# Stores cut at multiples of 4,096 bytes of a partition, in a grouped convolution block on eight cores

## The edit

Stores are no longer cut at chunks and half chunks (6,272 bytes of each partition), but at multiples of 4,096 bytes of a partition of `x_sb`: 23 stores of 2,048 float32 of each partition (8,192 bytes, 1,024 KB in all) and then three of 1,024 (4,096 bytes, 512 KB). A store may cover parts of two chunks and waits for the last block that it touches. `out` in DRAM holds the stores one after the other, and the host puts the pieces together from there. The steps of `LEVELLING` move to store numbers that lie at about the same bytes.

```diff
-LEVELLING = [(range(16, 19), 4), (range(19, 24), 3), (range(24, 32), 2)]
...
-def store_parts(c):
-
-    return [(0, KC // 2), (KC // 2, KC)] if pixels(c) == 2 * HALF else [(0, KC)]
-
-
-STORES = [(c, lo, hi) for c in range(N_CHUNKS) for lo, hi in store_parts(c)]
+PAGE = 1024
+STORE_ENDS = [PAGE * n for n in list(range(2, 47, 2)) + [47, 48, 49]]
+STORES = list(zip([0] + STORE_ENDS, STORE_ENDS))
+LEVELLING = [(range(12, 14), 4), (range(14, 18), 3), (range(18, len(STORE_ENDS)), 2)]
+
+
+def blocks_until(end):
+
+    return next(c * KC + k + 1 for c in range(N_CHUNKS) for k in range(KC) if place(c) + (k + 1) * pixels(c) >= end)
...
             def store(n):
-                c, lo, hi = STORES[n]
-                if c == N_CHUNKS - 1:
-                    sp.wait_ge(last_out_ready, hi)
-                else:
-                    sp.wait_ge(out_ready, c * KC + hi)
-                sp.dma_start(dram_part(out, c, lo, hi), on_chip(c, lo, hi)).then_inc(stored[n], 16)
+                lo, hi = STORES[n]
+                blocks, by_act = blocks_until(hi), (N_CHUNKS - 1) * KC
+                sp.wait_ge(out_ready, min(blocks, by_act))
+                if blocks > by_act:
+                    sp.wait_ge(last_out_ready, blocks - by_act)
+                rows = out[P * lo:P * hi].rearrange("(p f) -> p f", p=P)
+                sp.dma_start(rows, x_sb[:, lo:hi]).then_inc(stored[n], 16)
```

More of the change, by code:

```diff
@@ L193, in dram @@
             return buf[first_pixel(c) * C:(first_pixel(c) + pixels(c)) * C].rearrange("(p f) -> p f", p=P)
-        def dram_part(buf, c, lo, hi):
-            first = first_pixel(c) * C + lo * P * pixels(c)
-            return buf[first:first + (hi - lo) * P * pixels(c)].rearrange("(p f) -> p f", p=P)
         def on_chip(c, lo=0, hi=KC):
@@ L554 @@
         flat = np.asarray(result.results[core]["out"]).reshape(-1)
+        rows = np.concatenate([flat[P * lo:P * hi].reshape(P, hi - lo) for lo, hi in STORES], axis=1)
         for c in range(N_CHUNKS):
-            part = flat[first_pixel(c) * C:(first_pixel(c) + pixels(c)) * C]
-            for lo, hi in store_parts(c):
-                piece = part[lo * P * pixels(c):hi * P * pixels(c)].reshape(P, hi - lo, pixels(c))
-                images[core, first_pixel(c):first_pixel(c) + pixels(c), lo:hi] = piece.transpose(2, 1, 0)
+            piece = rows[:, place(c):place(c) + KC * pixels(c)].reshape(P, KC, pixels(c))
+            images[core, first_pixel(c):first_pixel(c) + pixels(c)] = piece.transpose(2, 1, 0)
     return images.reshape(IMAGES, H, W, C)
```

## What the kernel has to compute

```python
h = group_conv1x1(x, w1, b1)              # 512 channels to 128, 8 groups
h = relu(bn(h, bn1))
h = channel_shuffle(h, 8)
h = bn(bn(depthwise3x3(h, dw_w, dw_b), bn2), bn3)
h = bn(group_conv1x1(h, w2, b2), bn4)     # 128 channels to 512, 8 groups
return relu(x + h)                        # x: (32, 56, 56, 512) float32
```

## Baseline

| | before |
|---|---|
| median of 3 runs | 156.41 us |
| profiled execution, its own time | 156.05 us |
| its span (slowest core; the eight: 153.5 to 154.8) | 154.8 us |
| VectorE / TensorE / ScalarE busy | 132.0 / 127.6 / 127.0 us |
| HBM read / written | 25.81 / 25.69 MB |
| mean rate over the span | 333 GB/s |
| packets of the load and store queue, share of 16 engines' span | 96.0% |
| stores: count, KB each, median from issue to landing | 32, 784.0 KB, 9.1 us |
| loads: count, KB each | 14 of 1568.0 KB and 4 of 784.0 KB |
| last start of VectorE's maximum on the last chunk (L452), 0.57 us long | 146.3 us |

### Profiler output for the unedited kernel

How to read it: one execution, slowest core, us unless ns; L and a number is a source line. 1 busy time by engine, 2 the same in 40 slices (tenths; PEclk the granted TensorE clock), 3 DMA queues, 4 the chain that set the end, 5 groups by cost and what they waited for, 6 DMA issues and landing times.

```text
span 154.8 us, 1719 instructions; the slowest of 8 cores (153.5 to 154.8 us)
## 1 busy us (share of the span) xinstructions
PE 127.6 (82%) x528; PEld 53.6 (35%) x528; DVE 132.0 (85%) x172; ACT 127.0 (82%) x172; POOL 8.0 (5%) x30
## 2 busy tenths in 40 slices
PE   6261778889999999999999998999995959799700
PEld 2010242323433443434444433344442425353200
DVE  0066989999999999999999999999999999996500
ACT  3024088999999999999999999999999898999500
POOL 4058200000000000000000000000000000000000
PEclk9999999999999999999999999999999999999985
DMA  3999999999999999999999999999999999879997
GB/s 99 248 316 314 334 321 324 357 335 331 342 326 360 334 347 337 338 350 321 350 366 417 358 341 348 353 347 336 352 350 348 335 374 349 301 321 360 359 366 269
DMA packets 7353, 51.61 MB, mean 333 GB/s; under 512 B 816, under 2 KB 944, under 8 KB 5552
## 3 DMA queue, kind: packets, MB, share of 16 engines
q1 hardware_dynamic: 7200, 51.38, 96.0%
q10 hardware_dynamic: 144, 0.12, 0.3%
HBM read 25.81 MB, written 25.69 MB: 333 GB/s over the span
## 4 chain that ended last, share of the span: by engine, by line
DVE 58%; issue 16%; DMA 9%; PE 6%; ACT 4%; SPq 1%; DVEq 0%
DVE s_sb L416 55%; DMA x_sb<-x 9%; PE ps L485 4%; DVE s_sb L404 2%; PE ps L472 2%; ACT x_sb L347 1%; ACT ps L341 1%; ACT s_sb L331 1%; ACT r_sb L320 1%; SPq L233 1%; DVE x_sb L452 0%; DVEq L423 0%
## 5 line engine op out<-in xcount | busy, mean ns | idle before, releaser
L416 DVE SCALAR_TENSOR_TENSOR s_sb<-r_sb,const_sb,s_sb 128x770 f32<-128x770 f32 (+7 forms) x144 | 123.2, 920 | 2.2 <-ACT s_sb L331 0.5
L485 PE MATMUL ps<-s_sb,w_sb 128*128 128x392 f32 x256 | 96.7, 512 | 9.0 <-DVE s_sb L416 5.1
L485 PEld LDWEIGHTS ps<-s_sb,w_sb 128*128 128x128 f32 x256 | 44.4, 189 | 61.4 <-ACT ps L341 22.9
L341 ACT ACTIVATE ps<-x_sb,work_sb 128x784 f32<-128x784 f32 (+1 forms) x72 | 64.7, 901 | 0.0
L347 ACT ACTIVATE x_sb<-ps 128x784 f32<-128x784 f32 (+1 forms) x68 | 53.7, 818 | 2.0 <-PE ps L485 1.9
L472 PE MATMUL ps<-x_sb,const_sb 128*32 128x392 f32 x256 | 27.5, 544 | 8.3 <-DMA x_sb<-x 5.2
L320 ACT ACTIVATE r_sb<-ps,work_sb 128x784 f32<-128x784 f32 (+1 forms) x18 | 17.6, 977 | 9.1 <-PE ps L472 6.5
L472 PEld LDWEIGHTS ps<-x_sb,const_sb 128*32 128x32 f32 x256 | 6.7, 114 | 26.3 <-issue 13.9
L331 ACT ACTIVATE s_sb<-r_sb,work_sb,const_sb 128x784 f32<-128x784 f32 (+1 forms) x11 | 11.4, 1037 | 0.1
L376 DVE TENSOR_SCALAR sq_in<-const_sb 128x7 f32<-128x7 f32 x1 | 0.2, 170 | 8.0 <-DMA const_sb<-consts 8.0
L404 DVE TENSOR_SCALAR s_sb<-r_sb,const_sb,work_sb 128x784 f32<-128x784 f32 (+1 forms) x7 | 4.4, 626 | 1.5 <-POOL work_sb L293 1.5
(11 more groups left out here) (29 smaller groups left out, 6.3 us busy)
## 6 DMA issues: line engine op xcount, KB each, us to landing
out<-x_sb SPq DMA_DIRECT2D x32, 784.0 KB, 9.1
x_sb<-x SPq DMA_DIRECT2D x14, 1568.0 KB, 42.0
x_sb<-x SPq DMA_DIRECT2D x4, 784.0 KB, 29.3
const_sb<-consts ACTq DMA_DIRECT2D x1, 117.5 KB, 7.2
```

Of the source, the lines that this page charges most:

```text
L341: nc.scalar.activation(pair(t), by_bank(on_chip(c, k, k + 1)), ACT.Identity, bias=bias4[:, k:k + 1]).then_inc(seeded, 1)
L416: nc.vector.scalar_tensor_tensor(dst, rows(r_rows(lo + dr, hi + dr), dc), tap_column(dr, dc), dst, ALU.mult, ALU.add).then_inc(done, 1)
L485: last = nc.tensor.matmul(bank(t, h), w2_sb[:, k * P:(k + 1) * P], s_rows(top, top + HALF_ROWS), start=False, stop=True, skip_group_check= ...
```

## Expected

The prediction took the transfers, not the engines, to bound the kernel where the change acts. Its terms summed as 156.4 - 0.4 (hollow) - 0.1 (last store) - 0.3 (rows) = 155.6 us, range 154.3 to 156.9 us.

## Measured

The edit hardly moved the run time (+0.3%).

The changed kernel takes 157.16 us (median of 14 runs, 156.49 to 157.44) against 156.59 us of the kernel before on the same chips (14 runs). The ratio is 1.003 with a 95% interval of 1.0018 to 1.0042: slower by 0.3 to 0.7 us. The profiled execution has a span of 155.2 us, against 154.8 us before.

The account below looks back on a forecast made before the run.

Parts of the forecast that it names:

- The transfers, not the engines, set the end: Whole store phase: the 25.69 MB written set the end, about 73.6 us at 349 GB/s, whatever their cuts.
- the hollow at the step from three to two open stores: At 134 to 138 us the rate fell to 256 GB/s, costing 1.1 us; 0.4 us expected back.
- A third more bytes in flight: Open stores hold 1,024 KB, not 784, softening the step to two open; no shortage to cure after the hollow.
- the smaller last store: At the very end, a last store of 512 KB against 784 gives perhaps 0.1 us.
- 0.3 us from rows of 8,192 bytes at multiples of 4,096: In all stores, such rows may beat rows of 6,272 bytes; assumed 0.4% of 73.6 us, shown by no row.
- The rival: Stores' long rows meet in memory, moving at the loads' 341 GB/s: 1.7 us more; slower by over 0.2%, chance 0.23.

Follow-up runs that it names:

- the repeated change: The changed kernel unaltered, run again on the chip of the other experiments against the kernel before: 156.12 us, ratio 1.0023 (1.0011 to 1.0035).

## Afterwards

### Why the prediction was wrong

The main cause of the measured 0.3% is how much the open stores hold in the last quarter of the writing: until the last few stores two of 1,024 KB are open there, and two of 784 KB were before. With large stores up to three quarters of the bytes and 832 KB stores after that, the kernel took 0.9995 of the time before (0.9983 to 1.0007), so the loss was gone. With the old stores first and 1,024 KB stores in the last quarter it took 1.0019 (1.0008 to 1.0031), against 1.0023 (1.0011 to 1.0035) for the whole change on the same chip. With the old stores throughout and three of them open to the end, where two were, it took 1.0052 (1.0036 to 1.0068).

The forecast was 155.6 us, 0.8 us faster than 156.41 us; the kernel got slower, to 157.16 us, against 156.59 us of the kernel before beside it (so 0.2 us of the distance are not the change). Its steps:

- *The transfers, not the engines, set the end.* This held: the sync queue waited 60.5 us for earlier stores and 0.3 us for a block, and the time follows the stores in every experiment.
- *0.4 us of the hollow at the step from three to two open stores come back.* They did: 306 GB/s from 130 to 138 us became 325 on the slowest cores, which is 152 KB or 0.4 us. But 100 KB of them were lost again by 150 us, as the kernel before moved 365 and 351 GB/s where the changed one moved 358 and 340.
- *A third more bytes in flight helps at that step, and costs nothing after it; the smaller last store gains 0.1 us.* This is the step that failed. It saw no shortage to cure after the hollow, as the rate was 376 GB/s there, and so put the price of the larger open stores at nothing without a reason; at the end it looked only at the size of the very last store. The runs show a price in its place: the repeated change ended 0.34 us later in the mean of the runs, of which the mean core makes up 0.24 us (0.08 to 0.38), and with the large stores kept out of the last quarter nothing of it was left. In the profile of the slowest cores it shows as a stretch of 143 GB/s from 150 to 152 us, where 370 was moved before. Against 370 these are 2 x 227 = 454 KB; the last two stores then ran at 397 GB/s against 336 and gave back 2 x 61 = 122 KB. The 332 KB that are left, 0.9 us at 350 GB/s, less the 52 KB of lead from the step, make 280 KB, near the 262 KB which the changed kernel still moved after 154 us. Its span is only 0.4 us longer. But that stretch is a trace of the loss and not its price. With three of the small last stores open in place of two it was gone, and the ratio stayed at 1.0024; with one small store in place of three the ratio was 1.0022, with five 1.0021. Three stores of some 520 KB at the end of the old 784 KB stores brought hollows of the same kind for 1.0009 (0.9994 to 1.0023). So the smallness of the last stores is not the main cause. That it has a part is not ruled out: in this last kernel the mean core ended 0.14 us later (0.04 to 0.23).
- *0.3 us from rows of 8,192 bytes at multiples of 4,096.* No run or row shows this term: the slowest cores moved 347 and 351 GB/s from 100 to 110 and from 110 to 120 us in both kernels, and the mean of the eight cores was 348 and 352 GB/s before and 345 and 352 after. The kernel that keeps 18 of the 23 large stores and ends in smaller ones is between 0.3 us faster and 0.1 us slower than the one before, so a gain as small as the one assumed is not ruled out, and not shown.
- *The rival, long rows no faster than the loads, 158.1 us.* It was not that either, as the rates from 100 to 120 us show. The slower side was thought of only through the rate of a packet, and the change acted through the number of bytes open; the range, 154.3 to 156.9 us, left 0.5 us for a slower kernel.

What is shown and what is argued. That the stores of the last quarter carry the loss is shown, by taking the large ones out of it (0.9995) and by putting them only there (1.0019). That more open bytes there cost time is shown most clearly by number (three of 784 KB against two, 1.0052). By size it rests on 1,024 against 832 and 784 KB; there the sizes of the last few stores changed too, and only the kernel with one small store (1.0022, no long hollow) speaks for the large ones alone. The road from the bytes to the time is shown with three open: the 16 semaphore increments of a store came 3.1 us apart, against 0.8 us with two, and those of the last store were spread from 152.1 to 154.5 us on the mean core, against 153.6 to 154.2 us. For the larger stores it is open: in the changed kernel they came 1.3 us apart, but with large stores only at the end 0.9 us, no more than with the 832 KB stores that cost nothing. Why the transfers of a store run apart is not shown at all. A later mean core makes up 0.24 us of the 0.34 us of the repeated change and 0.65 us of the loss with three open; that the cores also end further apart, by 0.12 and 0.21 us, is inside the noise in these two, though it was 0.17 to 0.22 us, with intervals just above zero, in the three other kernels that keep 1,024 KB stores throughout.

The Trainium skill ("SBUF — State Buffer", section "The DMA setup-cost knee") puts a roughly fixed 2 us on every transfer and advises the largest transfers one can make. The rows here do not bear such a share out for the last store: it landed 3.0 us after its issue, but the store ahead of it was open too, and the 1,049 KB of both at 397 GB/s are 2.6 us of that. The advice would have spoken for the change, and near the end these runs show the other side of it.

### What to carry to other kernels

Where transfers bound a kernel and each waits for an earlier one, the quantity to tune near the end is bytes in flight, size times number open; the alignment of a row did nothing here. Changing the size of a transfer changes it silently, even where the limits on the number open are moved along to the same byte. A hollow in the rate is a reading, not a price: here filling the last one changed nothing, and of the 152 KB gained at the step 100 were gone 12 us later; compare the mean core over many runs, and look at the last slices of every core and not of the slowest alone.

### What the runs showed of the hardware

- Packets of 6,272 and of 8,192 bytes move at the same rate when all engines are busy: 347 and 351 GB/s in the same two windows of both kernels' slowest cores, and within 1% on the mean of the eight cores.
- The 16 semaphore increments of one store come apart by more the more is open: 3.9 us on the mean of the stores that landed from 100 to 120 us, with four to six of 784 KB open, 3.1 us from 140 to 148 us with three, 0.8 us with two.
- Two open stores of 512 KB reached a rate of 397 GB/s at the end of the changed kernel, more than the 351 GB/s of the body with its stores of 1,024 KB and more of them open.
- One more store of 784 KB open costs 0.5%, though the kernel is ahead of the old one for long. Its windows, core 6, with the old cuts and three open:

```profile
130.00:138.00 8.00, 7.14 (x22) 3.90 (x21) 7.86 (x14) 7.89 (x11) 0.00 (x0) 1.00 0.98 358
138.00:146.00 8.00, 7.60 (x20) 3.00 (x18) 5.28 (x11) 6.67 (x14) 0.00 (x0) 1.00 0.94 337
146.00:150.00 4.00, 0.00 (x0) 0.00 (x0) 0.40 (x1) 0.00 (x0) 0.00 (x0) 1.00 0.98 362
150.00:152.00 2.00, 0.00 (x0) 0.00 (x0) 0.00 (x0) 0.00 (x0) 0.00 (x0) 0.54 0.96 373
152.00:154.00 2.00, 0.00 (x0) 0.00 (x0) 0.00 (x0) 0.00 (x0) 0.00 (x0) 0.50 0.39 160
154.00:156.00 2.00, 0.00 (x0) 0.00 (x0) 0.00 (x0) 0.00 (x0) 0.00 (x0) 0.50 0.04 13
```

Against the kernel before it moved 8 x 52 = 416 KB more by 138 us, and from there to 152 us 8 x 28 = 224 KB less, 4 x 11 + 2 x 3 = 50 KB more. That is 242 KB gained over these windows, and at 152 us it had 2 x 160 + 2 x 13 = 346 KB left to move, where the kernel before had 2 x 336 + 2 x 3 = 678 KB; and yet its span is 155.7 us against 154.8. What it had left lay with few engines: 160 GB/s from 152 to 154 us at a share of 0.39, where the kernel before moved 336 at 0.90.
